# Two copies of an attention loop behind a branch: the normal copy placed first, the guarded one jumped over at the end

## The chip, the core and the metric

The kernel runs on one core of one Trainium2 chip. The metric is the device time in microseconds (us) of one execution. Engines are named as in the profile: PE (TensorE), DVE (VectorE), ACT (ScalarE), POOL (GpSimd), SP (SyncE, which here issues most transfers). PEq, DVEq and ACTq are the sequencers of these engines, which read the instructions and send the work on.

## What is computed

An input x of 16 x 256 tokens with 128 features goes through two residual blocks, attention and a mixture of experts, each wrapped in layer norms. Cut to what matters here, the attention is:

```
qq   = Q @ Wc2q + bc2q ;  kq = K @ Wc2q + bc2q
fid  = (qq . kq) / max(|qq| * |kq|, 1e-8)
aw   = 0.5 * fid * (1 + 0.1 * sin(pi * fid)) + 0.5 * (Q . K) / sqrt(HD)
heads = softmax(aw) @ V
...
x = x + layernorm(attention(layernorm(x)))
x = x + layernorm(experts(layernorm(x)))       # top-1 of 8 experts
```

The `max(..., 1e-8)` is the guard that this case is about. Where no product of norms is that small, the guard does nothing, and the norms can be multiplied into qq and kq beforehand.

## The kernel before

Each engine has one hand-written instruction stream; they meet through semaphores. The stages are: load and normalise x and make the u parts (qq and kq), q, k and v (to about 57 us); attention over 16 batches, NB = 16 (to about 273 us); the small feed-forward with its norms and the routing (to about 370 us); the experts, in 23 slots of 256 tokens.

**The order inside attention.** The list `units` numbers the PSUM work units ("max", "cos", "log", "weights") of all batches. `max_unit` (L1240) makes logits whose row maxima DVE takes in `top` (L1803); `cos_unit` (L1378) makes the cosines; ACT takes their sine (L949); DVE weighs them in `weight` (L1826); `logit_unit` (L1400, after transposes L1393) adds the scaled dot products, DVE adds in `logits` (L1856), ACT takes exponentials (L959), `pv` (L1413) multiplies with V, and `heads_out` (L964), `heads_back` (L1425) and `heads` (L1862, L1865) finish a batch. Three PSUM slots are reused in the order of `units`. The maxima of a batch are split by POOL (`split_max`, L747 and L749), turned by PE (`turn_max`, L1231), copied by ACT (`take_max`, L910) and carried to the operand `cqT` by two small transfers on SP, `put_max` (L536) and `get_max` (L540). `logit_unit(1)` of the batch waits for the second (`m_in`).

**Two copies.** Whether the guard is needed is found at run time: DVE writes a flag (L1812, semaphore `flag_ready`). PE, DVE and ACT then call `either` (L449 to L455), which waits for the flag, loads it into a register and branches. The guarded copy (`slow=True`) of all 16 batches stands first in the instruction stream, under `If(v != 0)`; the normal copy stands behind it, under `Else`. With this input the flag is 0, so the normal copy runs. Its end is directly followed by the next stage. POOL and SP have one copy only and no branch. The calls are `either(act, body)`, `either(pe, body)` and `either(dve, body)`.

Work that stands just ahead of `either`: PE makes `max_unit` (0,0), (0,1) and (0,2); DVE takes `top(0, 0)`, writes the flag and takes `top(0, 1)`; ACT loads its sine table (L937). The first work behind it: on PE `max_unit` (0,3), (1,0), `turn_max(0)` and three more units; on DVE `top(0, 2)`, `top(0, 3)` and four `top(1, n)`; on ACT `take_max(0)`. Behind the attention each of the three waits for `h_done`; then PE turns `u_sb` (L1498), ACT copies the result (L998), and DVE takes a reciprocal and `first_sum` (L1908).

`root_out` on POOL (L704 to L712) refines reciprocal roots and uses a part of the scratch tile `gb`, which the guarded copy uses too (`g_qrow`).

Of the kernel before, what the change touches and what calls it, by code (L numbers as in the profile page):

```python
# [22 lines left out]
def bass_sandwich(  # L23
# [7 lines left out]
):  # L31
    NB, S, C = x_d.shape
    H, _, HD = Wq.shape
    NQ = Wc2q.shape[2]
    FF = W1.shape[1]
    NE, _, EF = ew1.shape
    assert C == P and H * HD == P and S == 2 * P and FF == 4 * P and EF == 4 * P
    TPB = S // P
# [26 lines left out]
    with ctx:  # L65
        def sb(name, shape, dt=F32):
            return ctx.enter_context(nc.sbuf_tensor(name, shape, dt))
# [87 lines left out]
        late_s = sb("late_s", [P, 2496])  # L155
# [49 lines left out]
        gb = sb("gb", [P, 5, GT, P])  # L205
# [214 lines left out]

        turned_units = (0, 2)
        by_dve = list(itertools.accumulate(k != "log" or n not in turned_units for k, _, n in units))

        def slot_of(kind, b, n):
# [17 lines left out]
        def last_of(kind, b):  # L442
            return max(unit_no[kind, b, n] for n in range(HP))

        def batches(eng, body, slow):
            for b in range(NB):
                body(b, b % 2, b == 0, b == NB - 1, slow)

        def either(eng, body):  # L449

            eng.wait_ge(flag_ready, 1)
            v = eng.value_load(flag[0:1, 0:1], min_val=0, max_val=1)
            with eng.If(v != 0):
                batches(eng, body, True)
            with eng.Else():  # L455
                batches(eng, body, False)


        @block.sync
        def _(sp):  # L460
# [103 lines left out]
            def body(b, par, first, last, slow):  # L564
# [14 lines left out]
                zeros(ZA)  # L579

            batches(sp, body, False)

            left = NBLK * RS - z_at[0]
# [41 lines left out]
        def _(pool):  # L625
# [32 lines left out]
            def chain(ins):  # L658
                own_steps[0] += 1
                ins.then_inc(pool_own, 1)  # L660
                pool.wait_ge(pool_own, own_steps[0])
# [42 lines left out]
            def root_out(hh):  # L704
                lo, hi = PARTS[hh].start, PARTS[hh].stop
                r, n = inv[:, PARTS[hh], :], n2[:, PARTS[hh], :]
                y = gb[:, 4, :, :].rearrange("p a n -> p (a n)")[:, lo * 2 * H:hi * 2 * H].rearrange("p (t h) -> p t h", h=2 * H)
                pool.wait_ge(inv_rec, hh + 1)
                chain(nc.gpsimd.tensor_tensor(y, r, r, ALU.mult))
                chain(nc.gpsimd.tensor_tensor(y, y, n, ALU.mult))  # L710
                chain(nc.gpsimd.tensor_scalar(y, y, -0.5, 1.5, ALU.mult, ALU.add))
                nc.gpsimd.tensor_tensor(r, r, y, ALU.mult).then_inc(inv_h, 1)  # L712
# [18 lines left out]
            pool_rstd(7)  # L731
            split_qk(1)
            root_out(0)
            split_u(0)
            split_u(1)
# [32 lines left out]
            def body(b, par, first, last, slow):  # L768
                if not last:
                    split_max(b + 1)  # L770
                if b + 2 < NB:
                    split_u(b + 2)
                if b + QK0 < NB:
                    split_qk(b + QK0)
                xb = x_all[:, b * TPB:(b + 1) * TPB, :]
                nc.gpsimd.tensor_tensor(xb, xb, mv_all[:, 0, b * TPB:(b + 1) * TPB].unsqueeze(2).to_broadcast([P, TPB, C]), ALU.subtract)
                if first:
                    root_out(1)
                if b == NB - 2:
                    spread_weights()  # L780
                if last:
                    scale_weights()
# [75 lines left out]
        def _(act):  # L858
# [80 lines left out]
            def body(b, par, first, last, slow):  # L939
# [46 lines left out]
                if last:  # L986
                    heads_out(b)

            either(act, body)


            act.wait_ge(h_done, NB + 1)
# [193 lines left out]
        def _(pe):  # L1186
# [149 lines left out]
            def body(b, par, first, last, slow):  # L1336
# [132 lines left out]
                if last:  # L1469
# [2 lines left out]
                    pv(b, par, 1)  # L1472
                    heads_back(b)

            either(pe, body)


            pe.wait_ge(h_done, NB + 1)
# [160 lines left out]
        def _(dve):  # L1639
# [176 lines left out]
            def body(b, par, first, last, slow):  # L1816
# [77 lines left out]
                if last:  # L1894
                    take_weights_4()
                    heads(b)

            either(dve, body)


            dve.wait_ge(h_done, NB + 1)
# [376 lines left out]
```

## Time and profile before

| what | us |
| --- | --- |
| median of 3 runs | 485.62 |
| the runs | 486.45, 481.11, 485.62 |
| span of the profiled execution | 480.7 |
| lowest run (the nearest to the profiled execution) | 481.11 |

The span is the time from the first to the last instruction of one profiled execution. The page gives no device time of its own for it, so it is compared with the run nearest to it, 481.11 us, which lies 0.4 us above the span. The three runs differ by 5.3 us. PE is busy 77% of the span, DVE 76%, ACT 67%, POOL 49%. Times in the views are microseconds from the start of the span. In a chain or a timeline, the bracket behind a row says how long the engine was idle before it and what ended that; "issue" means that it waited for nothing that the profile shows.

### The profile page before, as it was taken

How to read it: one execution, taken by the hardware profiler on the slowest of the kernel's cores; microseconds unless marked ns; L12 is line 12 of the kernel's file. 1: busy time of each engine (PE TensorE's matmuls, PEld its weight loads, DVE VectorE, ACT ScalarE, POOL GpSimd, SP SyncE). 2: the span in 40 equal slices, each digit the busy share in tenths (PEclk: the TensorE clock that was granted, in tenths of full speed). 3: DMA queues.
4: the chain of work that ended last, by engine and by line, in shares of the span. 5: the costliest groups of instructions: out<-in, count | busy, mean ns of one | idle time of the engine just before them, and what ended most of it. 6: DMA issues, size and time to landing. Idle time of an engine off the chain costs nothing.

```text
span 480.7 us, 9097 instructions
## 1 busy us (share of the span) xinstructions
PE 370.3 (77%) x2782; PEld 264.4 (55%) x2782; DVE 366.4 (76%) x895; ACT 321.6 (67%) x612; POOL 235.5 (49%) x340
## 2 busy tenths in 40 slices
PE   0977458999999999999898799775010899999960
PEld 0755335566666666666555532645000699999950
DVE  5587559999999999999995434499798238867771
ACT  1347416999999999999985545666520666777630
POOL 7458307555555555555220203100547728887773
PEclk9997856999999999999987999997655699999995
DMA  8507531667776677667839990000103968987400
GB/s 206 22 0 168 124 99 43 166 169 169 168 168 167 166 170 166 169 168 168 182 100 135 142 135 12 1 1 1 35 28 86 288 188 231 248 242 206 112 16 0
DMA packets 87084, 60.86 MB, mean 127 GB/s; under 512 B 16189, under 2 KB 79681, under 8 KB 87030
## 3 DMA queue, kind: packets, MB, share of 16 engines
q1 hardware_dynamic: 79814, 54.69, 52.2%
q0 software_dynamic: 2496, 4.29, 2.6%
q10 hardware_dynamic: 4720, 1.25, 1.3%
q8 instruction: 24, 0.39, 0.4%
q14 instruction: 30, 0.25, 0.2%
HBM read 35.90 MB, written 25.21 MB: 127 GB/s over the span
## 4 chain that ended last, share of the span: by engine, by line
DVE 50%; PE 20%; issue 11%; POOL 10%; ACT 5%; DMA 2%; POOLq 0%; DVEq 0%; SPq 0%; ACTq 0%
DVE big L1826 13%; DVE mxs L1803 12%; POOL out_dram L842 6%; DVE big L1856 5%; POOL fst L835 2%; PE ps L1608 2%; PE ps L1205 2%; PE ps L1413 2%; PE ps L1505 2%; PE ps L1510 2%; DVE arena L2234 1%; DVE u_sb L1865 1%; DVE arena L2238 1%; DVE gb L1674 1%; ACT big L959 1%
## 5 line engine op out<-in xcount | busy, mean ns | idle before, releaser
L1803 DVE TENSOR_REDUCE mxs<-ps 128x4 f32<-128x1024 f32 x64 | 74.0, 1217 | 6.7 <-PE ps L1240 6.7
L1826 DVE SCALAR_TENSOR_TENSOR big<-big,ps 128x1024 f32<-128x1024 f32 x64 | 74.0, 1215 | 3.6 <-ACT big L949 3.6
L949 ACT ACTIVATE big<-ps 128x1024 f32<-128x1024 f32 x64 | 62.4, 1028 | 9.3 <-PE ps L1378 9.1
L828 POOL DMA_INDIRECT sorted_rows<-proj,sl_i x32 | 32.9, 1027 | 51.4 <-issue 43.7
L842 POOL DMA_INDIRECT out_dram<-arena,fidx x46 | 46.7, 1014 | 15.8 <-issue 10.5
L1608 PE MATMUL ps<-arena,big 128*128 128x256 f32 x184 | 46.0, 395 | 0.6 <-ACT arena L1147 0.6
L747 POOL CAST mtok<-mxs 128x16 bf16<-128x16 f32 x16 | 3.1, 197 | 87.1 <-DVE mxs L1803 87.1
L1240 PE MATMUL ps<-arena 96*128 96x256 bf16 x256 | 39.5, 284 | 7.3 <-issue 4.7
L1620 PE MATMUL ps<-big,arena 128*128 128x128 f32 x368 | 44.8, 275 | 0.0
L1620 PEld LDWEIGHTS ps<-big,arena 128*128 128x128 f32 x368 | 42.9, 192 | 0.3 <-ACT arena L1156 0.3
L1856 DVE TENSOR_TENSOR big<-big,ps 128x1024 f32<-128x1024 f32 x32 | 37.8, 1216 | 2.4 <-PE ps L1400 2.4
L1413 PE MATMUL ps<-big,vb 128*32 128x256 f32 x512 | 36.7, 408 | 1.9 <-DVE u_sb L1865 0.6
L1393 PE MATMUL ps<-ident,big 128*128 128x128 f32 x256 | 35.7, 283 | 2.8 <-DVE big L1826 2.7
L1608 PEld LDWEIGHTS ps<-arena,big 128*128 128x128 f32 x184 | 34.8, 200 | 5.0 <-DMA big<-in_L_ffn_w_dram 0.9
L1400 PE MATMUL ps<-arena 98*128 98x256 bf16 x256 | 37.1, 278 | 0.2 <-DVE big L1826 0.2
L1156 ACT ACTIVATE arena<-ps,eb_sb 128x256 f32<-128x256 f32 x92 | 36.0, 471 | 1.4 <-PE ps L1608 0.8
L959 ACT ACTIVATE big<-ps 128x1024 f32<-128x1024 f32 x32 | 32.8, 1024 | 3.3 <-PE ps L1400 3.1
L1141 ACT ACTIVATE x_all<-x_all 128x128 f32<-128x128 f32 x46 | 20.2, 488 | 20.1 <-DMA x_all<-sorted_rows 20.1
L1393 PEld LDWEIGHTS ps<-ident,big 128*128 128x128 f32 x256 | 28.4, 143 | 9.5 <-DVE big L1826 6.9
L2211 DVE TENSOR_TENSOR arena<-ps,x_all 128x256 f32<-128x256 f32 x23 | 9.8, 425 | 31.1 <-PE ps L1620 28.6
L1240 PEld LDWEIGHTS ps<-arena 96*128 96x128 bf16 x256 | 22.8, 100 | 18.3 <-issue 15.1
L959 ACT ACTIVATE big<-big 128x1024 f32<-128x1024 f32 x32 | 32.2, 1062 | 0.0
(347 smaller groups left out, 856.7 us busy)
## 6 DMA issues: line engine op xcount, KB each, us to landing
big<-in_L_ffn_w_dram SPq DMA_DIRECT2D x42, 256.0 KB, 3.4
qk_parts<-proj SPq DMA_DIRECT2D x16, 384.0 KB, 2.8
arena<-qk_parts SPq DMA_DIRECT2D x32, 192.0 KB, 3.7
sorted_rows<-zrow SPq DMA_DIRECT2D x16, 266.0 KB, 5.8
arena<-qk_parts SPq DMA_DIRECT2D x32, 128.0 KB, 3.9
x_all<-sorted_rows SPq DMA_DIRECT2D x23, 133.0 KB, 3.1
sorted_rows<-zrow SPq DMA_DIRECT2D x2, 1263.5 KB, 25.6
sorted_rows<-zrow SPq DMA_DIRECT2D x2, 1197.0 KB, 22.0
```

The lines of the kernel that those rows point to most:

```text
L842: nc.gpsimd.indirect_dma_start(out2, bass.IndirectOffsetOnAxis(ap=fidx[:, j, t:t + 1], axis=0), fres[j][:, t, :], None, bounds_check=NT * ...
L949: nc.scalar.activation(W[par][:, n, :], src, ACT.Sin, scale=PI * (1 - 1e-6)).then_inc(sin_ready, 1)
L959: nc.scalar.activation(W[par1][:, n, :], src, ACT.Exp, scale=0.05).then_inc(p_ready, 1)
L1240: mm = nc.tensor.matmul(o[:, c:c + S], cqT[b1 % 3][0:KC, 2 * n + h, qt * P:(qt + 1) * P], ckT[b1 % 3][0:KC, 2 * n + h, :], start=True, sto ...
L1393: nc.tensor.matmul(o[:, to:to + P], W[par][:, n, at:at + P], ident[:, :], is_transpose=True, start=(kt == 0 and qt == 0), stop=False, skip ...
L1400: mm = nc.tensor.matmul(o[:, c:c + S], ckT[i3][0:KC + 2, 2 * n + h, kt * P:(kt + 1) * P], cqT[i3][0:KC + 2, 2 * n + h, :], start=not turn, ...
L1413: mm = nc.tensor.matmul(hbank[32 * j:32 * j + 32, g * S:(g + 1) * S], vb[:, b1 * TPB + kt, h * VW:h * VW + 32], W[par1][:, h // 2, c:c + S ...
L1608: mm = nc.tensor.matmul(ps[:, 1 + 2 * par + c // 2, (c % 2) * TS:(c % 2 + 1) * TS], fw1[s % DEPTH][:, c * P:(c + 1) * P], fxT[par], start= ...
L1620: mm = nc.tensor.matmul(ps[:, 5 + s % 3, t * C:(t + 1) * C], fg[par][:, c, t * P:(t + 1) * P], fw2[s % DEPTH][:, c, :], start=(c == 0), st ...
L1803: nc.vector.tensor_reduce(mxs[:, b1 % 2, :, 2 * n:2 * n + 2], src, AX_X, ALU.max, negate=True).then_inc(unit_free, 1)
L1826: nc.vector.scalar_tensor_tensor(W[par][:, n, :], W[par][:, n, :], 10.0, f, ALU.add, ALU.mult).then_inc(unit_free, 1)
L1856: nc.vector.tensor_tensor(W[par][:, n, :], W[par][:, n, :], slot_of("log", b, n), ALU.add).then_inc(unit_free, 1)
```

## The change

`either` no longer uses `If` and `Else`. It branches to the guarded copy when the flag is not 0 and otherwise goes on with the next instruction, and that is now the normal copy. Since the guarded copy stands between the normal copy and the next stage, the normal copy ends with an unconditional branch over it. A branch hint for that jump is placed inside the normal copy, `tail` batches ahead of its end: 3 on PE, 8 on ACT and DVE. The guarded copy ends with a branch to the next instruction. `root_out` takes its scratch from a free part of `late_s` and no longer from `gb`; the four operations are the same.

```diff
+        def batches(eng, body, slow, lo=0, hi=NB):
+            for b in range(lo, hi):
...
+        def either(eng, body, tail):
 
             eng.wait_ge(flag_ready, 1)
             v = eng.value_load(flag[0:1, 0:1], min_val=0, max_val=1)
-            with eng.If(v != 0):
+            arms = [f"either_{eng.engine.name}_{k}" for k in ("fast", "slow", "end")]
+            only = {eng.engine}
+            eng.br_ne(v, 0, on_true=arms[1], on_false=arms[0])
+            with nc.body(arms[0], valid_engines=only):
+                batches(eng, body, False, 0, NB - tail)
+                ahead = eng.mark_branch_hint_location()
+                batches(eng, body, False, NB - tail, NB)
+                eng.br(arms[2]).branch_hint(ahead)
+            with nc.body(arms[1], valid_engines=only):
                 batches(eng, body, True)
-            with eng.Else():
-                batches(eng, body, False)
+                eng.br(arms[2])
+            nc.switch_bb(arms[2])
...
-                y = gb[:, 4, :, :].rearrange("p a n -> p (a n)")[:, lo * 2 * H:hi * 2 * H].rearrange("p (t h) -> p t h", h=2 * H)
+                y = late_s[:, 1024 + lo * 2 * H:1024 + hi * 2 * H].rearrange("p (t h) -> p t h", h=2 * H)
...
-            either(act, body)
+            either(act, body, 8)
...
-            either(pe, body)
+            either(pe, body, 3)
...
-            either(dve, body)
+            either(dve, body, 8)
```

Line numbers of the kernel after are 8 higher from `root_out` on: L1240 of before is L1248 of after.

On PE, before, the branch at the entry is followed by the guarded copy (its L1364 is the guard's `norm_rows`); the normal copy starts after the guarded copy's own end.

```order
L1240 MATMUL ps<-arena 128x256 x8
L452 TENSOR_LOAD flag
L452 ISA x2
L453 COMPARE_AND_BRANCH
L1240 MATMUL ps<-arena 128x256 x8
L1231 MATMUL ps<-ident_b,mtok 16x128 x2
L1240 MATMUL ps<-arena 128x256 x12
L1364 MATMUL ps<-ident,gb 8x128 x4
```

On PE, after, the same place. `cos_unit` of the normal copy (L1386) follows at once, and no guard row stands between.

```order
L1248 MATMUL ps<-arena 128x256 x8
L452 TENSOR_LOAD flag
L452 ISA x2
L455 COMPARE_AND_BRANCH
L1248 MATMUL ps<-arena 128x256 x8
L1239 MATMUL ps<-ident_b,mtok 16x128 x2
L1248 MATMUL ps<-arena 128x256 x12
L1386 MATMUL ps<-proj 128x256 x8
```

What moved is the normal copy: it now stands directly behind the branch. At the other end, PE before, the last batch runs on into the next stage (L1498); the branch there leads to the very next instruction.

```order
L1286 MATMUL ps<-proj 128x138
L1413 MATMUL ps<-big,vb 32x256 x16
L1425 MATMUL ps<-ident,hT 128x128 x4
L455 UNCONDITIONAL_BRANCH
L1498 MATMUL ps<-ident,u_sb 128x128 x8
```

On PE, after, the end of the normal copy: its branch (L460) is followed by the guarded copy, which it jumps over.

```order
L1294 MATMUL ps<-proj 128x138
L1421 MATMUL ps<-big,vb 32x256 x16
L1433 MATMUL ps<-ident,hT 128x128 x4
L460 UNCONDITIONAL_BRANCH
L1248 MATMUL ps<-arena 128x256 x8
L1239 MATMUL ps<-ident_b,mtok 16x128 x2
L1248 MATMUL ps<-arena 128x256 x12
L1372 MATMUL ps<-ident,gb 8x128 x4
```

On DVE, after, the new hint stands between the end of batch 7 (`heads`, L1873) and batch 8.

```order
L1811 TENSOR_REDUCE mxs<-ps 128x2x2 x4
L1870 RECIPROCAL hsum<-ps 128x16
L1873 TENSOR_TENSOR u_sb<-ps,hsum 128x256
L458 BRANCH_PREFETCH_HINT
L1834 SCALAR_TENSOR_TENSOR big<-big,ps 128x1024 x4
L1864 TENSOR_TENSOR big<-big,ps 128x1024 x2
```

The hint is one instruction more in each of the three streams; the engine work keeps its order. In the built program 748 PE instructions lie between the hint and its jump, 142 on DVE and 143 on ACT; the jump passes over about 5,000, 630 and 290 instructions.

## Rows read from the trace of the kernel before

**Rows 1.** The page: the span, and the queues that carry instructions.
```profile
span 480.7 us, 9097 instructions
...
q8 instruction: 24, 0.39, 0.4%
q14 instruction: 30, 0.25, 0.2%
```

**Rows 2.** The chain of waits from 50 to 80 us: start, us, what.
```profile
57.11 1.14 DVE mxs L1803
58.25 3.50 issue
61.76 1.88 PE ps L1240 x8
63.64 0.45 issue
64.09 2.37 DVE mxs L1803 x2
```

**Rows 3.** The instructions of L452 and L453 on the sequencers (ns min/median/max, start).
```profile
L452 DVEq TENSOR_LOAD <-flag x1: 615/615/615, 57.1 to 57.1; - x1
...
L453 ACTq COMPARE_BRANCH  x1: 54/54/54, 57.9 to 57.9; - x1
L453 PEldq COMPARE_BRANCH  x1: 3537/3537/3537, 58.1 to 58.1; - x1
L453 DVEq COMPARE_BRANCH  x1: 72/72/72, 58.1 to 58.1; - x1
```

**Rows 4.** The timeline around the branch: start, us, engine, line.
```profile
55.62 1.46 PE L1240 MATMUL ps<-arena 96*128 96x256 bf16 x8
...
64.09 3.49 DVE L1803 TENSOR_REDUCE mxs<-ps 128x4 f32<-128x1024 f32 x3 [5.85 <-PE ps L1240]
66.51 0.20 POOL L747 CAST mtok<-mxs 128x16 bf16<-128x16 f32 x1 [13.71 <-DVE mxs L1803]
...
67.47 0.36 ACT L910 COPY mrow<-ps 16x256 bf16<-16x256 bf16 x1 [10.10 <-PE ps L1231]
```

**Rows 5.** SP's timeline from 60 to 71 us.
```profile
64.87 0.42 SPq L521 DMA_DIRECT2D arena<-qk_parts  x1
67.86 0.30 SPq L536 DMA_DIRECT2D m_parts<-mrow  x1
70.33 0.23 SPq L540 DMA_DIRECT2D arena<-m_parts  x1
```

**Rows 6.** The transfer of L536, time to landing.
```profile
DMA to landing us min/median/max: 1.3/4.2/5.8
```

**Rows 7.** The timeline of the first logits.
```profile
76.64 1.04 PE L1400 MATMUL ps<-arena 98*128 98x256 bf16 x4 [0.20 <-DVE big L1826]
77.77 1.97 PE L1393 MATMUL ps<-ident,big 128*128 128x128 f32 x8
```

**Rows 8.** Busy time by stretch: us, then PE, PEld, DVE, ACT, POOL; granted clock.
```profile
74.00:80.00 6.00, 4.18 (x22) 2.71 (x22) 5.98 (x6) 4.15 (x5) 4.55 (x7) 0.50 0.01 1
80.00:86.00 6.00, 5.39 (x48) 3.72 (x47) 5.16 (x5) 5.58 (x6) 3.35 (x5) 1.00 0.43 111
98.00:110.00 12.00, 11.44 (x111) 7.44 (x112) 11.97 (x13) 11.94 (x15) 6.42 (x10) 1.00 0.69 167
```

**Rows 9.** The chain of waits at the end of attention.
```profile
271.13 0.59 ACT hT L964
...
271.77 0.67 PE ps L1425 x4
...
272.75 0.44 DVE u_sb L1865
...
273.24 0.67 PE ps L1498 x4
...
273.98 0.59 ACT arena L998
...
277.56 0.77 DVE proj L1908
```

More of the change, by code:

```diff
@@ L443, in last_of @@
             return max(unit_no[kind, b, n] for n in range(HP))
-        def batches(eng, body, slow):
-            for b in range(NB):
+        def batches(eng, body, slow, lo=0, hi=NB):
+            for b in range(lo, hi):
                 body(b, b % 2, b == 0, b == NB - 1, slow)
-        def either(eng, body):
+        def either(eng, body, tail):
             eng.wait_ge(flag_ready, 1)
             v = eng.value_load(flag[0:1, 0:1], min_val=0, max_val=1)
-            with eng.If(v != 0):
+            arms = [f"either_{eng.engine.name}_{k}" for k in ("fast", "slow", "end")]
[7 more added lines that the diff above has]
+            with nc.body(arms[1], valid_engines=only):
                 batches(eng, body, True)
-            with eng.Else():
-                batches(eng, body, False)
+                eng.br(arms[2])
+            nc.switch_bb(arms[2])
         @block.sync
```

## The prediction

> **What bounds the kernel now.** I read the page first, then the chain of waits around the two places that the change touches, then the sequencers' instructions at the branch, the timeline of each engine there, and the busy time by stretch.
>
> In the middle of attention nothing is to be had from a branch: from 98 to 110 us, one batch, DVE is busy 11.97 of 12.00 us and ACT 11.94 [rows 8]. The entry is another matter. The chain of waits shows DVE's maxima ending at 58.25 us, then 3.50 us of "issue", then PE at 61.76 [rows 2]. "Issue" says that PE waited for no engine and no transfer. The sequencers show what it was: the flag is loaded at 57.1 us (0.62 us on DVE), and PE's compare-and-branch begins at 58.1 and lasts 3,537 ns, where the same instruction takes 54 ns on ACT and 72 ns on DVE [rows 3]. All three branches are taken. PE's record holds the stall itself; on the other two the stall comes after the record. DVE's next instruction starts at 64.09, after 5.85 us of idle time [rows 4]. The profile puts that wait down to PE's L1240, but by the code `top(0, 2)` needs only the third unit, which PE made in the x8 group at 55.62 us, over at 57.08 [rows 4]. So I read DVE's gap as its own stall: from 58.1 + 0.07 = 58.18, when its branch was done, to 64.09, 5.91 us, of which the first 0.07 lie under `top(0, 1)`, which ends at 58.25 [rows 2]. ACT's stall is hidden: its next work waits for PE's L1231 until 67.47 [rows 4].
>
> The queues that carry instructions moved 24 and 30 packets [rows 1], 0.39 and 0.25 MB, so the streams are fetched while they run, and a taken branch to far code has to wait for such a fetch. [...]
>
> **The entry, step by step.** After the change the branch is not taken, and the next instruction is the normal copy.
>
> 1. PE. The branch starts at 58.05 to 58.1 and should take 0.05 to 0.07 us, as on ACT and DVE. L1240 then starts at about 58.2, not 61.76. Its first unit, half of 1.88 us, is ready at 59.1.
> 2. DVE. `top(0, 2)` can start when `top(0, 1)` ends, 58.25, since the branch is done by 58.18. It takes about 1.2 us (3.49 us for three), to 59.4. `top(0, 3)` needs PE's unit, ready at 59.1, so it follows without idling. DVE is the later of the two, and its shift counts: 64.09 - 58.25 = 5.84 us.
> 3. POOL, PE and ACT behind them wait for DVE: L747 at 66.51, then PE L1231, then ACT L910 at 67.47 [rows 4]. All had been idle, so all shift by 5.84, L910 to 61.63, done at 62.0.
> 4. The small transfers do not shift so far. `put_max` was issued at 67.86 and `get_max` at 70.33, but SP works in order and its six loads of q/k end at 64.87 + 0.42 = 65.29 [rows 5]. They hang on an earlier store, not on the branch, and stay. So `put_max` goes from 67.86 to 65.3, only 2.6 us earlier, and is now right behind those loads. Its landing took 2.5 us here (67.86 to 70.33 [rows 5]); over 16 batches it is 1.3 at least and 4.2 in the median [rows 6]. With the median, `get_max` is issued at 65.3 + 4.2 = 69.5, and its own landing is not recorded: at 1.3 to 2.5 us it arrives at 70.8 to 72.0. At best (1.3 for both) it arrives at 68.1.
> 5. `logit_unit(1)` stood at 76.64 [rows 7] and would go to 70.8. It waits 0 to 1.2 us; I take 0.6. PE's next step at 77.77 [rows 7] is right behind and on the chain, so the wait passes on.
>
> Entry: 5.84 - 0.6 = 5.2 us, ends 4.6 and 5.84. [...] From batch 1 on DVE is full, and the gain is carried rigidly to the end of attention.
>
> **The hint.** One sequencer instruction per engine. The nearest rows are the 54 and 72 ns of a branch [rows 3]. On DVE it lies under a 1.2 us operation that is already queued. Cost 0 to 0.2 us; I take 0. [...] `root_out` writes another tile with the same four operations: 0.
>
> **The exit, step by step.** Here a jump is added on all three engines. What each has to spare, from the chain [rows 9]:
>
> - ACT: its last copy starts at 271.13, and the sequencer reaches the jump then; it is wanted at 273.98: 2.85 us spare.
> - PE: last transposes sent off at about 271.8; wanted at 273.24: 1.4 us.
> - DVE: `heads` starts at 272.75; `first_sum` is wanted at 277.56, behind a reciprocal of 0.35: 4.4 us.
>
> If the hint has brought the target in, the jump costs what the fast records show, 0.05 to 0.07 us, inside all three spares: 0. The hint lies well ahead (3 batches of PE, 8 of the others). [...]
>
> If the hint does nothing: PE is back at 271.8 + 3.54 = 275.3, 2.1 us late; ACT, with DVE's 5.9, at 277.1, 3.1 us late; DVE at 278.7, after which `first_sum` is 1.5 late, less than ACT's delay. The largest counts: +3.1 us.
>
> **Sum.** 5.2 - 0 - 0 = 5.2 us. Against the profiled execution (481.1 with what lies around the span) that is 475.9; against the median of the runs, 485.62, it is 480.4. The runs before lie 5.3 us apart, as much as the whole effect; about 1% (4.9 us) is what a measurement of this kernel can tell from no change.
>
> **Rivals.**
>
> - A. *The hint has no effect and the exit stalls.* For it: a far jump costs 3.5 to 5.9 us where the trace has one, and nothing in it shows a hint at work. Against: the instruction exists for this and is placed far ahead. 5.2 - 3.1 = 2.1: 483.5 us. Chance 0.14.
> - B. *DVE really waited for PE at 64.09, as the profile says.* Then only PE's 3.5 us come back: 482.1. The code speaks against it. Chance 0.08.
> - C. *The stall is not the jump.* The fetch is needed anyway, because the code behind the branch isn't there when the branch resolves. Against: DVE and PE cross such borders through all of attention with DVE at 11.97 of 12. No change: 485.6. Chance 0.08.
> - D. *Slower: the hinted block pushes out the next block of the running code.* Then each engine stalls once in mid attention, where it had run on, and has to fetch; on DVE, which is full, all of 5.9 us are lost; and since the hint is spent, the exit stalls too. -5.2 + 5.9 + 3.1 = +3.8: 489.4. It decides as soon as one such stall falls on DVE. For it: ACT and DVE have over 140 instructions between hint and jump. Chance 0.05.
>
> **Numbers.** The forecast has 0.65. Its own range is the entry's ends (4.6 less 1 for the clock, and 5.84) with 2.5 us to each side for the runs: 477 to 484.5. With A, B and C inside, and a median that may fall on the faster runs, I give 475.5 to 486. Faster by over 1% (below 480.8): the forecast lies just across that line, 0.65 x 0.7, and a little of A and B: 0.48. Slower by over 1%: of D and of a bad clock, 0.05. The rest, 0.47, within 1%.
>
> **What would show each step.** PE's compare-and-branch falls to under 0.1 us, and "issue" of 3.5 us leaves the chain. DVE's maxima run on from about 58.3 without a gap. `put_max` stands at about 65.3, and the first L1408 on PE (L1400 before) between 70.8 and 72. In the steady part a batch stays at 11.97 us; a batch of 17 would be D. At the end the idle time before L1506 and L1916 is as before, under A it is 2 to 3 us longer and a branch record of some 3.5 us stands at L460. I am wrong if DVE still idles near 58 us, if the exit costs over 1 us, or if attention ends less than 4 us earlier.

## The result, and the profile after

The change made the kernel slower: 487.47 us (median of 16 runs, 486.03 to 489.34) against 484.13 before (16 runs, 481.11 to 486.67), ratio 1.0064 with a 95% interval of 1.0044 to 1.0085. In the profiles, the entry gave 5.35 us, where 5.2 had been forecast, and the exit took 9.4, where nothing had been.

The page of the kernel after, its span and its queues of instructions, to [rows 1]:

```profile
span 484.9 us, 9103 instructions
...
q8 instruction: 24, 0.39, 0.4%
q14 instruction: 28, 0.23, 0.2%
```

At the entry, the sequencers' branch (L455), to [rows 3]:

```profile
L455 ACTq COMPARE_BRANCH  x1: 53/53/53, 57.5 to 57.5; - x1
L455 DVEq COMPARE_BRANCH  x1: 55/55/55, 57.7 to 57.7; - x1
L455 PEldq COMPARE_BRANCH  x1: 92/92/92, 57.7 to 57.7; - x1
```

The chain of waits there, to [rows 2]:

```profile
57.77 2.44 DVE mxs L1811 x2
60.21 0.05 issue
60.26 0.21 POOL mtok L755
```

PE's branch fell from 3,537 to 92 ns, and DVE's next maximum starts at 57.77 us, 0.1 after its branch, where it had started 5.98 us after it. The "issue" of 3.50 us has left the chain. That alone does not say whether DVE's gap at 64.09 [rows 4] had been its own jump or a wait for PE, since both jumps are gone; e6 below tells them apart. The steady part is unchanged, and in this profile the clock rose with the work: 0.96 from 74 to 80 us, where it was 0.50. To [rows 8]:

```profile
74.00:80.00 6.00, 5.44 (x47) 3.63 (x45) 5.07 (x5) 5.59 (x6) 3.10 (x4) 0.96 0.41 102
...
98.00:110.00 12.00, 11.44 (x113) 7.43 (x112) 11.97 (x13) 11.94 (x15) 6.46 (x11) 1.00 0.67 179
```

From DVE's branch to its last `heads` it was 272.75 - 58.11 = 214.64 us before [rows 3, 9] and is 266.95 - 57.66 = 209.29 after: 5.35 us less. That is one pair of profiles. By DVE's timeline the first `heads` stands 40.7 us behind DVE's branch before and 35.2 to 35.7 in every run with the new entry on all engines, so a gain of 4.9 to 5.5 us holds there. At the last `heads` the stretch is 209.2 to 209.4 us after, in e2 and e10, but 210.6 to 211.6 in e1, e3, e7, e8, e9 and e12. Those six also have a stretch of 3.4 us at the lower granted clock (0.50) at about 226 to 227 us (237 in e7), which the other three and the kernel before do not have. That the entry's gain arrived whole in this profile is in part luck.

At the exit, the hint (L458) and the jump (L460) on each sequencer:

```profile
L458 ACTq BRANCH_PREFETCH_HINT  x1: 57/57/57, 161.6 to 161.6; - x1
L458 DVEq BRANCH_PREFETCH_HINT  x1: 56/56/56, 164.7 to 164.7; - x1
L458 PEldq BRANCH_PREFETCH_HINT  x1: 55/55/55, 222.2 to 222.2; - x1
```

The hint itself takes 55 to 57 ns.

```profile
L460 ACTq COMPARE_BRANCH  x1: 57/57/57, 265.3 to 265.3; - x1
L460 PEldq COMPARE_BRANCH  x1: 10335/10335/10335, 266.0 to 266.0; - x1
L460 DVEq COMPARE_BRANCH  x1: 69/69/69, 267.0 to 267.0; - x1
```

The timelines of PE and DVE there, to [rows 9]:

```profile
265.96 0.66 PE L1433 MATMUL ps<-ident,hT 128*128 128x128 f32 x4 [0.70 <-ACT hT L972]
276.36 1.12 PE L1506 MATMUL ps<-ident,u_sb 128*128 128x128 f32 x4 [9.74 <-issue]
```

```profile
266.95 0.42 DVE L1873 TENSOR_TENSOR u_sb<-ps,hsum 128x256 f32<-128x256 f32 x1
267.56 0.35 DVE L2134 RECIPROCAL std<-mv_all 128x32 f32<-128x32 f32 x1 [0.18 <-DVE u_sb L1873]
281.15 0.75 DVE L1916 SCALAR_TENSOR_TENSOR proj<-ps,vecs_c,xnT 128x512 f32<-128x512 f32 x1 [13.24 <-PE ps L1513]
```

Two engines tell two stories. DVE jumps over 630 instructions and idles 0.18 us. PE's jump takes 10.3 us, and everybody waits for PE. From DVE's last `heads` to `first_sum` it was 277.56 - 272.75 = 4.81 us before [rows 9] and is 281.15 - 266.95 = 14.20 now: 9.4 us lost. Of these, 8.92 lie ahead of PE's first work behind the jump (276.36 - 266.95 = 9.41, where it was 0.49), and 0.47 behind it (281.15 - 276.36 = 4.79, where it was 4.32), in a stretch where the granted clock is 0.50 after and 0.76 before (273 to 280 us). 5.35 - 9.39 = -4.0, and the spans differ by 4.2. I name that stretch of DVE, `heads` to `first_sum`, "the exit" below.

What goes on around the jump is seen in the busy time by stretch (last columns: granted clock, share of the transfer engines, GB/s):

```profile
266.00:273.00 7.00, 0.62 (x4) 0.38 (x4) 1.03 (x3) 0.00 (x0) 2.56 (x12) 0.71 1.28 146
273.00:280.00 7.00, 2.91 (x10) 1.97 (x11) 0.00 (x0) 1.17 (x2) 0.00 (x0) 0.50 1.24 150
```

PE, DVE and ACT mostly stand still, but the transfer engines are full (share 1.28 and 1.24, 146 and 150 GB/s). SP's timeline has the six zero fills of `sorted_rows` issued since 243 us, the last four of them of 1.2 MB each:

```profile
243.12 25.19 SPq L556 DMA_DIRECT2D sorted_rows<-zrow  x6
```

The page counts the packets of the instruction queues (q8, q14) as a share of the same 16 transfer engines, so a fetch may have to wait there. That is the reading that the experiments test.

### The profile page after: what moved, and what is told of

The parts are those of the page before. It is cut to its first block, busy times and chain, and to the rows that moved or that the text cites. A ratio compares the mean times of both kernels' runs of the same rounds, so it can differ in the third digit from the quotient of the medians.

```text
span 484.9 us, 9103 instructions
## 1 busy us (share of the span) xinstructions
PE 372.4 (77%) x2782; PEld 266.1 (55%) x2782; DVE 366.5 (76%) x895; ACT 321.5 (66%) x612; POOL 236.1 (49%) x340
## 4 chain that ended last, share of the span: by engine, by line
DVE 30%; PE 26%; ACT 20%; issue 12%; POOL 8%; DMA 2%; POOLq 0%; SPq 0%; DVEq 0%; ACTq 0%
ACT big L967 6%; DVE big L1834 6%; DVE mxs L1811 6%; POOL out_dram L850 5%; PE ps L1616 5%; ACT big L957 4%; PE ps L1628 4%; DVE big L1864 2%; ACT L957 2%; PE ps L1421 2%; PE ps L1513 2%; PE ps L1213 2%; ACT L967 2%; PE ps L1518 2%; POOL fst L843 1%
## 5 line engine op out<-in xcount | busy, mean ns | idle before, releaser
L1248 PE MATMUL ps<-arena 96*128 96x256 bf16 x256 | 40.0, 287 | 3.4 <-DVE big L1864 2.1
L1248 PEld LDWEIGHTS ps<-arena 96*128 96x128 bf16 x256 | 23.0, 101 | 14.8 <-issue 11.4
## 6 DMA issues: line engine op xcount, KB each, us to landing
sorted_rows<-zrow SPq DMA_DIRECT2D x16, 266.0 KB, 5.7
```

Source lines behind the costliest of these rows:

```text
L1248: mm = nc.tensor.matmul(o[:, c:c + S], cqT[b1 % 3][0:KC, 2 * n + h, qt * P:(qt + 1) * P], ckT[b1 % 3][0:KC, 2 * n + h, :], start=True, sto ...
```

## Experiments

Three questions: does a hint do anything; why did it not help PE; what is the price of a far jump, with and without the fills? All kernels have the same entry as the kernel after, except e5 and e6. Times are medians, with the ratio to the kernel before, run on the same chip (its median was 484.36, 484.78 or 486.07 us on the three chips used, so compare ratios rather than times across runs).

**e1, no hints.**

```diff
-                ahead = eng.mark_branch_hint_location()
-                eng.br(arms[2]).branch_hint(ahead)
+                eng.br(arms[2])
```

> The kernel after without the three branch hints. In the profile after, DVE went through its jump in 0.18 us of idle time, while PE's jump took 10.3 us. If hints work on DVE and ACT and only PE's fails, DVE's next instruction after its jump (L2132) now stands several us after the jump instead of 0.6, PE's jump still takes about 10 us, and the time stays at that of the kernel after or up to 3 us above it. If hints do nothing on any engine, all rows stay as they are: DVE idle 0.2 us, PE 10 us, time within 0.2% of the kernel after.

Measured: 487.54 us, ratio 1.0054 (1.0025 to 1.0082). The jumps, and DVE behind its jump:

```profile
L459 ACTq COMPARE_BRANCH  x1: 38/38/38, 266.8 to 266.8; - x1
L459 PEldq COMPARE_BRANCH  x1: 9674/9674/9674, 267.4 to 267.4; - x1
L459 DVEq COMPARE_BRANCH  x1: 51/51/51, 268.4 to 268.4; - x1
```

```profile
275.02 0.35 DVE L2133 RECIPROCAL std<-mv_all 128x32 f32<-128x32 f32 x1 [6.22 <-issue]
```

DVE now idles 6.22 us instead of 0.18: the hint works on DVE. (Before, the reciprocal followed `heads` without a gap.) PE's jump is as long as with the hint, and since PE is the last, the time does not change.

**e2, hints nearer to the jump.** On PE 301 instructions ahead instead of 748, on DVE 62 instead of 142, on ACT 31 instead of 143.

```diff
-            either(act, body, 8)
+            either(act, body, 2)
...
-            either(pe, body, 3)
+            either(pe, body, 1)
...
-            either(dve, body, 8)
+            either(dve, body, 3)
```

> Hints nearer to the jump: PE 1 batch ahead instead of 3, DVE 3 instead of 8, ACT 2 instead of 8. If PE's hint was lost because it stood too far ahead, PE's jump falls from 10.3 us to under 1 us and the time falls by some 9 us against the kernel after, to about 478. If the fetch that the hint asks for starts only late and waits behind the zero fills, PE's jump stays at about 10 us, time about 487. DVE may begin to stall if 3 batches are too near.

Measured: 487.82 us, ratio 1.007 (1.0039 to 1.0102); PE's jump 9,560 ns. DVE:

```profile
274.32 0.35 DVE L2134 RECIPROCAL std<-mv_all 128x32 f32<-128x32 f32 x1 [6.92 <-issue]
```

PE's hint had not stood too far ahead. DVE's is lost at 62 instructions and kept at 142.

The streams are fetched in pieces: one packet of 16 KB each on q8 (0.39 MB in 24 packets) and of 8 KB on q14 (0.23 MB in 28). That q8 carries PE's is read from the table below: wherever PE stalls, its jump ends 1.4 to 1.7 us behind a packet of q8. In e3 below, three packets start on q8 between PE's hint at 223.4 and its jump at 268.8 us, 748 instructions apart. From this I estimate some 250 instructions for a piece of PE's and half of that, some 125, for one of 8 KB.

The last packets on q14 ahead of the jumps start at 222.7 and 225.3 us in the kernel after, at 223.0 and 225.7 in e1 and at 222.6 and 225.1 in e2; which of them is DVE's the trace does not say. The next ones start only behind the jumps, at 271 to 272. So in the kernel after DVE's target was there over 40 us ahead of its jump at 267.0. In e2 DVE's hint was read at 224.5, about when those fetches were under way, and it came too late; e1 and e2 have 30 packets on q14, the kernel after 28. So a hint seems to have to be read before the piece that holds the jump is entered, which fits 62 and 142 against 125. The piece's border itself is seen in no row. The expectations of e7, e8 and e10 call such a piece a block; how far ahead of the jump it begins is my estimate there.

**e3, late zero fills.** The four large fills are issued behind `h_done`.

```diff
-            for i in range(4):
-                zeros(left * (i + 1) // 4 - left * i // 4)
             sp.wait_ge(h_done, NB + 1)
+            for i in range(4):
+                zeros(left * (i + 1) // 4 - left * i // 4)
```

> The kernel after with the four large zero fills of sorted_rows (4.9 MB) issued after the end of attention instead of ahead of it. If PE's jump is long because its instruction fetch waits behind the zero fills in the transfer engines, it falls from 10.3 to 3.5 us (the length of the jump at the entry before) without help from the hint, or to under 1.5 us with it; the time falls by 6.8 to 9 us, to 478 to 481. If the length has nothing to do with the fills, it stays at about 10 us and the time at 487 or above, as the fills now run longer into the next stage.

Measured: 481.46 us, ratio 0.9934 (0.99 to 0.9967).

```profile
L460 PEldq COMPARE_BRANCH  x1: 1665/1665/1665, 268.8 to 268.8; - x1
```

The transfers from 262 to 270 us, queues and the rate in 40 slices of 0.2 us:

```profile
GB/s 0 0 0 0 0 0 0 0 0 0 0 0 0 0 0 0 0 0 0 0 0 0 0 0 0 0 0 0 0 82 0 0 0 0 0 0 41 0 0 0
...
q8 instruction: 1, 0.02, 0.7%
q14 instruction: 1, 0.01, 0.3%
```

The jump falls from 10.3 to 1.7 us, close to the 1.5 that I gave with a working hint and far below the 3.5 without; the time is 0.5 us above what I gave. And the trace shows the hint at work: the one packet of 16 KB (q8, PE) starts at the end of the slice from 267.8 to 268.0, 0.8 us before PE's jump at 268.8. It was asked for ahead of the jump, only not early enough. Without the hint there is no such packet (e12). The exit is 274.87 - 269.80 = 5.07 us.

**e5, late zero fills in the kernel before** (the edit of e3 on the kernel before, as a control).

> The kernel before with only the four large zero fills issued after the end of attention. Control for the run with late fills: if these were worth something by themselves, this one is faster than before by as much; if their only effect is on the jump at the exit, it stays within 0.3% of before, 484.4.

Measured: 483.19 us, ratio 0.9979 (0.9947 to 1.0011). No effect that can be told from zero; at most half a per cent.

**e12, late zero fills and no hints** (e3 with the edit of e1).

> The kernel after with late zero fills and without hints: a jump to far code with idle transfer engines. PE's jump should take 3.4 to 3.6 us as at the entry before, against 1.67 us with the hint and 9.7 us without hint behind the fills; DVE should idle 4 to 6 us. Time 482.5 to 484.5. If the hint gave PE nothing, PE's jump is 1.7 us and the time 481.5.

Measured: 481.2 us, ratio 0.9907 (0.9878 to 0.9936).

```profile
L459 PEldq COMPARE_BRANCH  x1: 3519/3519/3519, 268.8 to 268.8; - x1
```

The transfers from 266 to 270 us, the rate in slices of 0.1 us, first here and then in e3:

```profile
GB/s 0 0 0 0 0 0 0 0 0 0 0 0 0 0 0 0 0 0 0 0 0 0 0 0 0 0 0 0 0 0 82 0 0 0 0 0 0 164 0 0
```

```profile
GB/s 0 0 0 0 0 0 0 0 0 0 0 0 0 0 0 0 0 0 0 164 0 0 0 0 0 0 0 0 0 0 0 0 82 0 0 0 0 0 0 0
```

The 16 KB (164 in a slice of 0.1 us) start at 269.8 here, 1.0 us behind the jump, and at 268.0 in e3, 0.8 us ahead of it. In e12 nothing at all moves from 256 us to the jump (0 GB/s).

```profile
272.81 0.35 DVE L2133 RECIPROCAL std<-mv_all 128x32 f32<-128x32 f32 x1 [2.60 <-issue]
```

The bare price of a far jump on PE is 3.5 us, as at the entry before (3,537 ns [rows 3]); the fills add 6.2 us (9.7 in e1), the late hint saves 1.85 (1.67 in e3). DVE idles 2.6 us, less than the 4 to 6 expected. At the entry before, the two packets on q14 start only at 61.6 and 62.0 us, 3.5 us and more behind the branches; what held them is not shown. The time, too, is below the 482.5 to 484.5 that I gave. By ratio e12 is not behind e3, as 1.85 us would have it; the intervals overlap, and what a hint is worth in idle times comes from the profile alone.

**e7, PE's stream shifted by 180 instructions.**

```diff
             pe.wait_ge(consts_ready, 4)
+            for _ in range(360):
+                pe.wait_ge(consts_ready, 4)
             turn_x(0)
```

(The compiler puts two such waits in one instruction: L1298 has 180 instructions, and the page counts 9,283 where the kernel after has 9,103.)

> [...] If the hinted fetch starts when the block with the jump is entered, and that was a few dozen instructions before the jump, it now starts some 10 us earlier: PE's jump falls from 10.3 us to 0 to 4 us, time 477 to 482. If the hint on PE has no effect at all, the jump stays at about 10 us, 487.

Measured: 490.5 us, ratio 1.0102 (1.0044 to 1.016); the jump:

```profile
L460 PEldq COMPARE_BRANCH  x1: 351/351/351, 279.3 to 279.3; - x1
```

```profile
21.49 1.94 PE L1202 MATMUL ps<-ident,gb 128*128 128x128 f32 x8 [21.49 <-issue]
```

The time is a miss, and my own making: I had thought the waits hidden in PE's idle start, but each takes 0.108 us (the 180 start from 1.9 to 21.2 us), and PE's first matmul moved from 9.69 to 21.49 us. The jump is the answer: 0.35 us behind the same zero fills. PE's hint works when the jump stands elsewhere in the stream. That the hint is needed there too is shown for the other place only, by e8 and e11.

**e8, the tail moved behind the join.** The last `pv`, `pv` and `heads_back` on PE are the same in both copies. They now stand once, behind the jump, which comes 73 instructions earlier.

```diff
                 if last:
                     weights_4()
+                if common:
                     pv(b, par, 0)
                     pv(b, par, 1)
                     heads_back(b)
 
             either(pe, body, 3)
+            body(NB - 1, (NB - 1) % 2, False, False, False, True)
```

(With `common`, all that stands above in `body` is left out.)

> The kernel after with PE's last 73 instructions of batch 15 (pv and heads_back of that batch, the same in both copies) moved behind the join, so that PE's jump stands 73 instructions earlier in its stream and in the fetch block ahead of the one that it stood in. If the hinted fetch starts when the block with the jump is entered, it starts some 10 us or more ahead of the jump and is done in time even behind the zero fills: PE's jump takes about 0.35 us as in the padded kernel, the 5.8 us of the entry are kept, time 478 to 480, ratio to before 0.987 to 0.991. If the long jump comes from the transfer load alone and not from where the jump stands, it stays at 8 to 10 us and the time at 486 to 488.

Measured: 478.85 us, ratio 0.9885 (0.9854 to 0.9917).

```profile
L460 PEldq COMPARE_BRANCH  x1: 455/455/455, 263.1 to 263.1; - x1
L460 ACTq COMPARE_BRANCH  x1: 57/57/57, 267.1 to 267.1; - x1
L460 DVEq COMPARE_BRANCH  x1: 69/69/69, 268.7 to 268.7; - x1
```

```profile
264.15 0.48 PE L1294 MATMUL ps<-proj 128*128 128x138 f32 x2
265.07 1.93 PE L1421 MATMUL ps<-big,vb 128*32 128x256 f32 x32 [0.44 <-ACT big L967]
267.70 0.66 PE L1433 MATMUL ps<-ident,hT 128*128 128x128 f32 x4 [0.70 <-ACT hT L972]
```

The jump's 0.46 us lie under matmuls that PE had queued. The exit is 273.50 - 268.69 = 4.81 us, exactly that of the kernel before. The hint and all fills are as in the kernel after. There q8 has a packet at 259.3 us and the next at 273.2, behind the jump at 266.0; here it has one at 259.6 and none until 271.4, and 23 in all instead of 24. That fits a jump that stands one piece earlier.

**e11, the tail moved and no hints** (e8 with the edit of e1).

> The kernel with PE's last instructions moved behind the join, without the hints. If the hint is what hid PE's jump there, the jump now takes 8 to 11 us behind the zero fills (it stands at 263 us, where the fills hold the transfer engines), and DVE stalls some 6.6 us: time 485 to 488. If it was the place of the jump alone, PE's jump stays under 0.5 us and the time at 479 to 481.

Measured: 491.87 us, ratio 1.0146 (1.0093 to 1.0199).

```profile
L459 PEldq COMPARE_BRANCH  x1: 9739/9739/9739, 263.3 to 263.3; - x1
L459 ACTq COMPARE_BRANCH  x1: 38/38/38, 276.9 to 276.9; - x1
L459 DVEq COMPARE_BRANCH  x1: 51/51/51, 278.6 to 278.6; - x1
```

The place alone does nothing: without the hint PE's jump is 9.7 us again. The time is above what I gave. PE's jump now delays ACT's and DVE's last work, so that their own jumps come after it (276.9 and 278.6) and add to it, where in e1 they lay beside it. DVE idles 3.74 us, not 6.6; the fills are running out by then (137 GB/s from 278 to 281 us, 65 from 281 to 283):

```profile
282.72 0.35 DVE L2136 RECIPROCAL std<-mv_all 128x32 f32<-128x32 f32 x1 [3.74 <-issue]
```

**e9, tail moved and late zero fills; e10, 70 instructions of shift and late zero fills.**

```diff
             pe.wait_ge(consts_ready, 4)
+            for _ in range(140):
+                pe.wait_ge(consts_ready, 4)
             turn_x(0)
```

> The kernel with PE's last instructions moved behind the join, and the late zero fills as well. If the jump is already hidden by the move, the late fills add nothing at the exit: within 0.3% of the kernel with the move alone, plus or minus what the control shows for late fills by themselves. If the transfer load still holds the fetch up, this one is faster by several us.

> The kernel after with late zero fills and 70 waits that are met already at the start of PE's program (7.5 us of a 7.7 us idle stretch), which put PE's jump 70 instructions later in its fetch block. With late fills alone the jump took 1.67 us. If what counts is how early the block with the jump is entered, it now takes 0.35 to 0.45 us, as when the jump was moved 73 instructions the other way, and the time is 478 to 480.5. If moving the jump later does not help, it stays at 1.7 us, time 481.5.

Measured: e9 478.38 us, ratio 0.9864 (0.9824 to 0.9905), PE's jump 366 ns; nothing to be told from e8. e10 476.94 us, ratio 0.984 (0.9783 to 0.9896).

```profile
L460 PEldq COMPARE_BRANCH  x1: 1140/1140/1140, 265.3 to 265.3; - x1
```

For e10 I had expected 0.35 to 0.45 us and a time of 478 to 480.5. 70 instructions bought only 0.5 us (1.67 to 1.14). The packet starts at 263.7, 1.6 us ahead of the jump, where it was 0.8 in e3. So, if the request comes at the same instruction in both, PE's sequencer passed these 70 in some 0.8 us, 0.011 us each, where the 748 behind the hint of e3 took 45.4 us (223.4 to 268.8), 0.061 each; both are my estimates from these times, and no run isolates the reason. It sufficed: the jump ends at 266.41, and PE's next work waits for DVE until 266.74.

**e6, PE in the old order, DVE and ACT in the new one.** Only `either(pe, ...)` goes back to `If` and `Else`.

> PE keeps the order of the kernel before (guarded copy first, jump at the entry, none at the exit), DVE and ACT have the order after. PE's branch at the entry takes 3.5 us again and DVE's first maximum starts at 58 us. The second maximum waits for PE until about 62.7, so about 2.4 of the 5.8 us remain; the exit costs nothing: 481.5 to 482.5. If PE's jump at the exit is not what took the gain away, it stays at 487.

Measured: 482.8 us, ratio 0.9958 (0.9924 to 0.9991), 0.3 us above what I gave. PE's branch at the entry (L471) takes 3,353 ns, from 57.3 to 60.7, and there is no stall at the exit, 276.98 - 272.17 = 4.81 us. So PE's jump at the exit is what turned the change's sign; DVE and ACT jump there as in the kernel after. DVE at the entry:

```profile
57.39 1.23 DVE L1820 TENSOR_REDUCE mxs<-ps 128x4 f32<-128x1024 f32 x1 [0.19 <-issue]
61.87 2.36 DVE L1820 TENSOR_REDUCE mxs<-ps 128x4 f32<-128x1024 f32 x2 [3.25 <-PE ps L1257]
```

`top(0, 2)` starts at once, while PE is still in its jump: in the kernel before it had waited for DVE's own jump, and not for PE. `top(0, 3)` does wait for PE. The first `heads` stands 38.95 us behind DVE's branch, so 1.7 of the 5.5 us are kept.

**The packets of PE's jump.** For each run, the packet on q8 that starts last ahead of the jump where a hint came in time to move it there, and first behind the jump elsewhere. The starts are read from the transfers in slices of 0.05 to 0.1 us, the times from the queue's share of the 16 engines.

| run | hint / fills | jump starts | packet starts | packet takes | jump ends behind the packet |
| --- | --- | --- | --- | --- | --- |
| before, entry | no / no | 58.05 | 1.0 behind | 1.1 | 1.4 |
| e12 | no / no | 268.81 | 1.0 behind | 1.0 | 1.5 |
| e1 | no / yes | 267.39 | 6.5 behind | 1.5 | 1.7 |
| e11 | no / yes | 263.32 | 6.6 behind | 1.6 | 1.5 |
| e2 | yes / yes | 265.99 | 6.6 behind | 1.3 | 1.7 |
| after | yes / yes | 265.97 | 7.2 behind | 1.6 | 1.5 |
| e3 | yes / no | 268.82 | 0.8 ahead | 0.9 | 1.5 |
| e10 | yes / no | 265.27 | 1.6 ahead | 1.2 | 1.5 |
| e8 | yes / yes | 263.13 | 3.5 ahead | 1.3 | |
| e7 | yes / yes | 279.31 | 6.2 ahead | 1.4 | |
| e9 | yes / no | 263.02 | 8.8 ahead | 1.0 | |

Wherever PE stalled, its jump ends 1.4 to 1.7 us behind the end of this packet, with fills and without. So the fills' price lies ahead of the packet: 1.0 us from jump to packet without them, 6.5 to 7.2 with them. The packet itself takes 0.9 to 1.6 us. In e7, e8 and e9 it is inferred that the packet named brings the target: no later one starts ahead of the jump, and the jump is short.

## Why the prediction was wrong

- **The reading of the entry was right.** 5.2 us forecast, 5.35 measured at the end of attention in this profile and 4.9 to 5.5 at the first `heads` in all. DVE's gap was its own jump (e6: rival B falls), and it was a jump and not a fetch that was due anyway (rival C falls). The small transfers cost less than the 0.6 allowed: SP's loads, too, ran ahead, and `put_max`, at 67.86 before [rows 5], stood at 63.4 and not at 65.3. The 1 us for the clock at the bad end of the range is a term that no run shows: the granted clock was 0.50 from 74 to 80 us before [rows 8], and after, in this profile, it rose with the work, at about 74.4 us, and was 0.96 there. (Its best case for `get_max` is 65.3 + 2 x 1.3 = 67.9, not 68.1; nothing hangs on it.)
- **The step that failed is the exit:** "If the hint has brought the target in, the jump costs what the fast records show ... The hint lies well ahead (3 batches of PE, 8 of the others)." That is right for DVE (0.18 us idle) and wrong for PE. I took the distance of the hint for the lead of the fetch. The runs show otherwise: PE's hint at 301 or 748 instructions made no difference (e2), the fetch in e3 starts 0.8 us ahead of the jump though the hint was read 45 us earlier (223.4), and with the jump elsewhere in the stream the same hint gives 0.35 us (e7) and 0.46 us (e8). That the fetch is asked for when the piece with the jump is entered is the simplest reading of all of these; the request itself stands in no row, so this trigger is not shown. Two things stay open. In e12 nothing at all is fetched at the place where e3 fetches the target. And if the request in the kernel after stood as far ahead of the jump as in e3 (1.0 us ahead of the packet, so some 1.8), it waited 9.0 us behind the fills where e1's waited 6.5, so that the lead was worth nothing there.
- **Rival A was the right place with the wrong price.** It gave +3.1 us, with PE's 3.54 us from an entry where less moved (91 GB/s, share 0.30, from 58 to 61.5 us). Behind the zero fills PE's jump takes 9.6 to 10.3 us, without a hint (e1, e11) and with one that comes too late, so the exit costs 9.4. The price is the wait of the fetch for the transfer engines (1.0 us to the packet in e12, 6.5 in e1), and the rows to ask were those of the transfers around 265 us; in the kernel before they are full there too (148 GB/s, share 1.24, from 266 to 273 us). I had looked at what the jump costs, and not at what it queues behind.
- **Rival D did not happen.** A batch stays at 11.97 us with the hint, and DVE's timeline shows no gap over 0.5 us from 85 to 240 us. Nothing speaks for a hint pushing out the running code.
- **The size.** The range ended at 486.0, the result is 487.47, and the forecast was 480.4. The median that I started from (3 runs) was 1.5 us above that of 16. That hid a part of the miss: from 484.13 the forecast would have been 478.9. And I took the profiled execution to be 0.4 us longer than its span, where the runs after show 1.7 to 1.8 us; it only matters for the comparison with the profile.

One thing looks odd at first: e8's span is only 2.0 us shorter than that of before (478.7 against 480.7), while the medians differ by 5.9. The executions that were profiled explain it. That of before was short (span 480.7 plus 1.75 is 482.4, 2.4 below the median 484.78), that of e8 long (480.45, 1.6 above 478.85). In e8's profile the granted clock was 0.50 for 3.4 us at 226 us, where that of before was full. What brings such stretches is open.

## What to carry to other kernels

Here a taken branch to far code cost a fetch, and the fetch cost what stood ahead of it in the transfer engines: PE's jump took 3.5 us where they moved nothing (e12) or 91 GB/s (the entry before), and 9.6 to 10.3 us behind the fills (150 GB/s in the kernel after). Put the usual path behind the branch without a jump. If it must jump out, give it a hint well ahead (on DVE 142 instructions sufficed and 62 did not), look at what is being transferred then, and check in the trace that the jump is short: the distance of the hint alone (301 or 748 instructions on PE) did not decide it here, the jump's own place in the stream did. Common code moved behind the join is a cheap way to shift the jump, and here it turned 0.6% slower into 1.2% faster.

## What I had not expected of the hardware

- What PE's hint saved here went with how early its packet started, and not with how early the hint was read. On DVE the distance counted: 0.18 us of idle time with a hint 142 instructions ahead, 6.9 with one 62 ahead. PE's jump took 10.3, 1.7, 1.1, 0.46 and 0.35 us with the same hint and other places or loads, as the target's packet starts 7.2 us behind the jump or 0.8, 1.6, 3.5 and 6.2 ahead of it.
- PE's jump with its target not yet there took 3.5 us with idle transfer engines (e12) and 9.6 to 10.3 us behind 1.2 MB fills; DVE's idle time behind its jump was 2.6 us in e12, 3.7 in e11, 5.9 at the entry before and 6.2 to 6.9 in e1 and e2.
- A wait that was already met took 0.108 us of PE's sequencer where many stood in a row (e7: 180 of them start from 1.9 to 21.2 us).
